# Projection weights asked for behind the first blank rows, a clearing moved from GpSimd to VectorE, and fourteen unread products ahead of the first softmax scores

### Which function is being tuned?

```python
logits = jnp.einsum('bsd,de->bse', context, Wg) + bg
scores_topk, idx_topk = jax.lax.top_k(logits, K)          # K = 2 of 8 experts
weights = jax.nn.softmax(scores_topk, axis=-1)
...
y = jnp.einsum('bsef,efd->bsed', h, W2) + b2              # h = relu(x W1 + b1), per expert
out = jnp.einsum('bsed,bse->bsd', y, combine)
```

```python
scores = jnp.einsum('bhqd,bhkd->bhqk', q, k) / math.sqrt(d_k)
attn = jax.nn.softmax(scores, axis=-1)
ctx = jnp.einsum('bhqk,bhkd->bhqd', attn, v)
```

### What does the change do?

There are three edits.

1. SyncE asks for `context_wk` and `context_wv` right behind `blank_rows(0)`, ahead of chunks 2 to 7 and of `blank_rows(1)` to `(4)`.
2. The clearing of the part of `xn` moves from GpSimd's list to the head of VectorE's. TensorE's wait for GpSimd's constants moves from the head of its list into `rank`, for group 0.
3. In the stream phase's opening TensorE does 8 products of the kind of `fill` behind turning chunk 0, and 6 behind turning chunk 1, into the bank `psm`. The 14 at item 4 stay.

```diff
                 if c == 1:
                     sp.wait_ge(cleared.sem, cleared.done(0))
                     blank_rows(0)
+                    for n, p in enumerate(projections):
+                        sp.dma_start(wk[:, cols(n, D)], p.w_k).then_inc(weights_in.sem, 16)
+                        sp.dma_start(wv[:, cols(n, D)], p.w_v).then_inc(weights_in.sem, 16)
...
             for g in range(1, len(FRONT)):
                 blank_rows(g)
-            for n, p in enumerate(projections):
-                sp.dma_start(wk[:, cols(n, D)], p.w_k).then_inc(weights_in.sem, 16)
-                sp.dma_start(wv[:, cols(n, D)], p.w_v).then_inc(weights_in.sem, 16)
...
         def _(pool):
             pool.memset(k.eps[:], EPS).then_inc(eps_ready.sem, 1)
-            pool.memset(k.xn[:].rearrange("p s n -> p (s n)")[:, :opened_by(*FRONT[0]) * TPB * DW].bitcast(F32), 0.0) \
-                .then_inc(cleared.sem, 1)
...
             pe.wait_ge(loaded.sem, loaded.done(1))
-            pe.wait_ge(pair.ready.sem, pair.ready.done(0))
...
+            dve.memset(k.xn[:].rearrange("p s n -> p (s n)")[:, :opened_by(*FRONT[0]) * TPB * DW].bitcast(F32), 0.0) \
+                .then_inc(cleared.sem, 1)
             dve.wait_ge(loaded.sem, loaded.done(1))
             dve.wait_ge(pair.ready.sem, pair.ready.done(0))
...
     def rank(self, pe, g, ps):
         W = FRONT[g][1] * self.E
+        if g == 0:
+            pe.wait_ge(self.ready.sem, self.ready.done(0))
         pe.wait_ge(self.picked.sem, self.picked.done(g))
...
-    FILL_AT, FILL = 4, 14
+    FILL_AT, FILL, OPENING = 4, 14, (8, 6)
...
-            def fill():
-
-                norm_bank()
-                for _ in range(FILL):
-                    pe.matmul(psn[:], k.context[:, 0, 0, :], k.context[:, :TPC, 0, :], start=True, stop=True)
+            def fill(bank, count):
+
+                for _ in range(count):
+                    pe.matmul(bank[:], k.context[:, 0, 0, :], k.context[:, :TPC, 0, :], start=True, stop=True)
...
                 if n == FILL_AT:
-                    fill()
+                    norm_bank()
+                    fill(psn, FILL)
...
-            turn_norm(before, "before", 0)
-            turn_norm(before, "before", 1)
+            for c in range(2):
+                turn_norm(before, "before", c)
+                fill(psm, OPENING[c])
```

More of the change, by code:

```diff
@@ L222, in _ @@
                     blank_rows(0)
+                    for n, p in enumerate(projections):
+                        sp.dma_start(wk[:, cols(n, D)], p.w_k).then_inc(weights_in.sem, 16)
+                        sp.dma_start(wv[:, cols(n, D)], p.w_v).then_inc(weights_in.sem, 16)
+                    for n in biased:
+                        sp.dma_start(bk[:, n:n + 1], projections[n].bias_k).then_inc(weights_in.sem, 16)
+                        sp.dma_start(bv[:, n], projections[n].bias_v.rearrange("d o -> (d o)").partition_broadcast(128)) \
+                            .then_inc(weights_in.sem, 16)
             for g in range(1, len(FRONT)):
                 blank_rows(g)
-            for n, p in enumerate(projections):
-                sp.dma_start(wk[:, cols(n, D)], p.w_k).then_inc(weights_in.sem, 16)
-                sp.dma_start(wv[:, cols(n, D)], p.w_v).then_inc(weights_in.sem, 16)
[L228 to L231, removed]
             for n, (by_column, _) in enumerate(turned_bias):
```

### Where does the old version spend its time?

The page is one execution under the profiler, slowest core; times in us unless marked ns, Lnnn a source line. Parts: engine busy times, 40 slices in busy tenths (PEclk is TensorE's granted clock), DMA queues, the critical chain, the costliest instruction groups (busy, mean ns, idle before and its releaser), DMA issues. The chain is left out here.

```text
span 1938.2 us, 35944 instructions
## 1 busy us (share of the span) xinstructions
PE 1491.5 (77%) x10667; PEld 1252.0 (65%) x10667; DVE 1065.7 (55%) x3300; ACT 993.5 (51%) x2139; POOL 949.8 (49%) x1319
## 2 busy tenths in 40 slices
PE   3559954699994278888401993899999999899987
PEld 3349954488994167777401993577777776788865
DVE  4612227553223567776510223578877888565677
ACT  2324437464333477887400442467777665566643
POOL 4645533583552321210075555468544376475766
PEclk9679975799997589999555996599999999899999
DMA  6458841213763133231032653444333345376622
GB/s 257 146 175 233 233 127 62 91 45 116 215 214 123 64 84 99 85 90 44 1 113 91 219 191 100 127 126 132 110 98 99 104 125 189 118 209 180 195 71 74
DMA packets 207682, 250.68 MB, mean 129 GB/s; under 512 B 34752, under 2 KB 159056, under 8 KB 206736
## 3 DMA queue, kind: packets, MB, share of 16 engines
q1 hardware_dynamic: 186128, 203.89, 35.2%
q0 software_dynamic: 21376, 44.61, 6.9%
HBM read 152.25 MB, written 96.14 MB: 128 GB/s over the span
## 5 line engine op out<-in xcount | busy, mean ns | idle before, releaser
L1312 POOL DMA_INDIRECT out_rows<-m_yr,ids x220 | 210.5, 957 | 240.1 <-DVE ids L1490 196.0
L1436 ACT ACTIVATE m_hf<-m_psu,m_b 128x256 f32<-128x256 f32 x284 | 116.7, 470 | 290.9 <-PE m_psu L1381 290.8
L1394 PEld LDWEIGHTS m_psy<-m_raw,m_hf 128*128 128x128 f32 x1760 | 213.3, 192 | 5.5
L1394 PE MATMUL m_psy<-m_raw,m_hf 128*128 128x128 f32 x1760 | 213.8, 275 | 0.0
L1381 PE MATMUL m_psu<-m_xt,m_raw 128*128 128x256 f32 x880 | 211.9, 384 | 2.2 <-DVE m_xt L1479 1.2
L3565 DVE TENSOR_REDUCE a_mx<-a_pss 128x4 f32<-128x512 f32 x256 | 172.8, 678 | 43.5 <-PE a_pss L3308 39.9
L3478 ACT ACTIVATE Y<-a_psx 128x512 f32<-128x512 f32 x256 | 151.2, 598 | 64.4 <-PE a_psx L3325 56.1
L1381 PEld LDWEIGHTS m_psu<-m_xt,m_raw 128*128 128x128 f32 x880 | 161.0, 193 | 20.9 <-issue 3.1
L878 POOL DMA_INDIRECT in_rows<-Y,sent_to x128 | 136.2, 1064 | 70.6 <-issue 37.8
L3325 PEld LDWEIGHTS a_psx<-a_stat,a_ring 128*128 128x128 f32 x1024 | 155.8, 205 | 22.2 <-issue 11.1
L3325 PE MATMUL a_psx<-a_stat,a_ring 128*128 128x128 f32 x1024 | 164.6, 285 | 0.7 <-ACT a_stat L3470 0.2
(11 more groups left out here) (477 smaller groups left out, 3523.2 us busy)
## 6 DMA issues: line engine op xcount, KB each, us to landing
m_raw<-in_L0x_w SPq DMA_DIRECT2D x39, 512.0 KB
m_raw<-in_L0f_w SPq DMA_DIRECT2D x39, 512.0 KB
select<-in_rows SPq DMA_DIRECT2D x110, 136.0 KB
last_rows<-xn SPq DMA_DIRECT2D x24, 512.0 KB, 5.4
a_ring<-mov_long SPq DMA_DIRECT2D x384, 32.0 KB
a_stat<-stat_long SPq DMA_DIRECT2D x48, 256.0 KB
m_xr<-last_rows SPq DMA_DIRECT2D x96, 128.0 KB
out_rows<-m_yr SPq DMA_DIRECT2D x96, 128.0 KB
```

What stands on the lines that cost most here:

```text
L1312: pool.indirect_dma_start(k.out_rows[:], bass.IndirectOffsetOnAxis(ap=k.ids[:, n:n + 1], axis=0), yr[:, b % OUT, i], None).then_inc(y_out[ ...
L1394: last = pe.matmul(psy[b % 2][:, D * i:D * i + D], hf[:, b % 2, f * B + D * i:f * B + D * i + D], raw[:, v, UP + f * D:UP + f * D + D], st ...
L1436: last = act.activation(hf[:, b % 2, part], psu[b % 2][:, part], func, bias=b1[:, v, f:f + 1])
```

### What were the times without the change?

| | us |
|---|---|
| median of the runs shown | 1941.54 |
| the profiled execution | 1939.91 |
| its span | 1938.2 |
| TensorE busy | 1491.5 (77%) |
| VectorE busy | 1065.7 (55%) |
| ScalarE busy | 993.5 (51%) |
| GpSimd busy | 949.8 (49%) |

### Faster or slower?

The edit saved 0.72% of the run time.

| | before | after |
|---|---|---|
| median of 20 runs each, same chip, us | 1941.99 | 1928.20 |
| lowest and highest run, us | 1929.05 to 1957.69 | 1918.24 to 1942.83 |
| the profiled execution, us | 1939.91 | 1921.19 |
| its span, us | 1938.2 | 1919.3 |
| 17th send of GpSimd starts, us | 49.04 | 34.77 |

The ratio of the times is 0.9928, with a 95% interval from 0.9903 to 0.9954: 13.8 us less, between about 9 and 19. The forecast was 1927, 13.3 us less.

The account below looks back on a forecast made before the run. No single engine was taken to fill the span; GpSimd's sends, with a 13.87 us hole, end the opening phase. 12.9 + 0.4 = 13.3 us off 1939.9 gave 1926.6, stated as 1927 us, range 1914 to 1937.

Parts of the forecast that it names:

- The weights' move: Opening phase: with the weights asked for earlier, TensorE's wait goes and VectorE starts group 2 12.9 us earlier.
- The reserve of 6 us: Opening phase: the weights land some 6 us before TensorE needs them, at about 18.7 us.
- Rival C: Opening phase: the weights still take 17.5 us and land late, at 22.1 us; time 1930 us, chance 0.08.
- The early start: Opening phase: group 0 starts 0 to 0.8 us earlier, part lost again at group 1; 0.4 us taken, halfway.
- What GpSimd takes: Opening phase: GpSimd's sends take the whole gain of 13.3 us, the seventeenth starting near 35.7 us.
- the limit that the prediction gave as 14.7 us: Opening phase: most gain possible if GpSimd itself bounds, 13.87 us of hole plus 0.8 us of early start.
- From the phase to the end: Rest of the kernel: the 13.3 us won in the opening phase come off the whole time, giving 1926.6 us.
- Clearing on VectorE: Start of the kernel: VectorE clears in 2.5 us, as long as GpSimd takes, while otherwise idle; cost 0.
- The unread products: Stream phase's opening: eight cost 3.2 us and six 2.4 us, both inside holes; cost 0, gain 0, bounds 0 and 15.5.
- a granted clock of 1.00 at items 1 to 3: Stream phase: sign that the forecast is wrong; it expected 0.50 from 1225 - 13 us to item 4.
- rival B: Stream phase: the unread products raise the clock and it lasts through the hole, 15.5 us more; 1911 us, chance 0.06.
- Rival E: Item 4: after the shift the fourteen products don't raise the clock, costing 23 us and more; over 1950 us, chance 0.02.

Follow-up runs that it names:

- weights_only: Kernel before with only the two weight transfers moved right behind the first blank rows; ratio 0.9957.
- weights_mid: Changed kernel with the weights asked for behind all chunks but ahead of the later blank rows; ratio 0.9962.
- no_opening: Changed kernel without the 8 and 6 unread products at the start of the stream phase, the fourteen at item 4 kept; ratio 0.9934.
- opening_only: Kernel before with only the 8 and 6 unread products added at the start of the stream phase; ratio 0.9996.
- lift_item1: no_opening with the fourteen unread products at item 1 instead of item 4; ratio 0.9949.
- no_item4: Changed kernel without the fourteen unread products at item 4, the 8 and 6 kept; median 1937.08 us, ratio 0.9997.

### Why the prediction came out, step by step

**The weights' move: 12.9 us forecast, right.** `weights_only` gives it by itself. VectorE's group 2 begins at 23.77 us there, 13.1 us before the kernel before. `context_wv` landed before 18 us, TensorE did not wait for it, and group 2's scores in the changed kernel came at 23.02 us, at the early edge of the 23 to 24 forecast. The reserve of 6 us was also right (17.91 less 11.9), and `weights_mid` shows what lies past it. Rival C's premise, that `context_wv` takes 17.5 us from the new place too, fell: 7.0 us.

**The early start: 0.4 us forecast; 0.77 where it arises, 0.3 where it would count.** I took half because group 1's ranks stand behind products that wait for later chunks. They did not wait: TensorE's group 1 scores moved from 15.16 to 14.40 us, released by VectorE's first scores, not by a transfer. So the reason for halving was wrong. But in the nine profiles with this edit TensorE's first scores lie between 4.78 and 5.26 us, and at the next phase's first send the middle one of the seven with both edits is 0.3 us ahead of `weights_only`, less than executions differ by. That 0.4 lies near this is luck.

**What GpSimd takes: 13.3 us forecast; 14.3 at the seventeenth send and 14.8 at the next phase in this profile, 13.2 to 14.3 and 13.2 to 14.8 over the seven profiles with both edits.** The forecast lies inside. In this profile two things came on top. One is the early start. The other I had not costed: VectorE's group 2 itself became shorter. The instruction that writes `sent_to` for it started at 48.08 us before, 11.25 us behind the scores, and starts at 33.70 now, 10.68 behind them, and the two waits of 0.58 and 0.39 us that stood at its second pair of subtractions are not there now. In `no_opening` they were there again (0.32 and 0.39 us), group 2 took 11.37 us, and the seventeenth send waited 0.76 us for it. In the changed kernel's profile the sends so reached the limit that the prediction gave as 14.7 us, where GpSimd itself bounds; in such an execution any further gain in this phase would have to come out of the sends.

**From the phase to the end: nearly whole.** Set side by side instruction by instruction, VectorE and ScalarE in the profile after are 14.5 us ahead at 150 us, 14.2 at about 690 us and 13.6 to 13.9 from 900 to 1240 us. Then the lead grows to 21.0 us between 1262 and 1280 us, where the profile of before was still at 0.50 and that of after at 1.00, and ends at 18.9. That growth is the earlier rise, which `weights_only` and `no_opening` show without the unread products and `opening_only` without the other two edits. In the seven profiles with both of those edits the lead over the profile of before is 12.2 to 14.5 us at 150 us, and up to 3 us of it are gone by 1240. So the opening phase accounts for the size of the median's 13.8 us; that nothing of the stream phase's clock is in it is not shown.

**Clearing on VectorE: cost 0, right.** It takes 2.55 us against GpSimd's 2.59 for the same memset; the first blank rows are asked for 0.46 us later, which nobody waits for. GpSimd's constants run beside it at their old durations (its last one, of 128x128, 0.20 us in both cases). The Trainium skill (SBUF — State Buffer, "Who interferes with whom") says that a VectorE instruction with at most one source in SBUF, outside the modes in which it uses two ports, does not contend with GpSimd; the trace agrees by these durations.

**The unread products: cost 0 and gain 0, right in sum, wrong in the reasons.** Two steps of the working fell. I said that the raised clock would fall in item 0's hole of 3.2 us. It fell earlier, behind the idle time of 2.58 us between the two turnings, while the six products were running; what I had as the cause of the fall is taken up below. And I said that the busy stretch behind the hole does not raise the clock, "as they don't today". I had one execution to go by. Of the ten profiles in which nothing stands in the hole and items 1 to 3 are as before, seven rose by themselves 23 to 25 us behind the hole, in the middle of item 2 (the changed kernel among them), and three did not: two rose in the fourteen products at 42 us, one, without those, at 63. So "a granted clock of 1.00 at items 1 to 3", which I had set down as a sign against me, did come, and it isn't rival B's: kernels without the opening products show it as well. What tells the two kinds of execution apart I did not find; PE is busy for all but about 0.85 us in both. Six of the seven have the weights moved, and one of the three has: whether the move makes the early rise likelier, ten executions do not say.

How idle time and the clock go together was less plain than I took it to be. The idle stretches of 2.58, 2.77 and 2.78 us at the raised clock each had a drop in them or within 1.2 us behind them. But I had concluded from a single hole, at 59.6 us, that the clock must fall in a hole of this length, and the same trace has another that says the opposite. TensorE waits 2.92 us for a transfer (`a_stat`) at the raised clock, and keeps it (columns as in the earlier trace rows):

```profile
767.10:770.00 2.90, 0.01 (x1) 0.00 (x0) 0.70 (x2) 0.86 (x2) 0.00 (x0) 1.00 0.72 149
770.00:774.00 4.00, 3.93 (x28) 3.60 (x28) 3.40 (x7) 2.42 (x4) 0.24 (x1) 1.00 0.10 23
```

All fourteen profiles have this wait: in nine, at 2.26 to 3.16 us, the clock stayed, in five, at 3.08 to 3.59 us, it fell.

The Trainium skill (TensorE: Matmul & The Clock Gate, "Why this matters for your kernels"), which I had weighed there, is borne out in part. Its second half, that a gap between bursts brings the clock down, fits the drops just told and not the waits that kept it. Its first half, that continuous work brings the full clock, came 23 to 63 us late in nearly unbroken work in small products, and not at all in the 30 unbroken us of `no_opening` shown above; the measurement decides.

**Rival B** fails in the strong form too: with its hole filled, the clock fell at the next, 2.77 and 2.78 us for ScalarE, in both profiles of that kind. Its price was about right: in `lift_item1`'s profile a rise that came 10.5 us behind the hole and lasted added 13.5 us of lead by 1280 us. **Rival E** had the right place and too high a price: without any lift at item 4 the kernel loses some 13 us and not 23, because the items do raise the clock by themselves in the end; and with the fourteen it did not occur.

### What carries over to other kernels?

A small transfer that a later step needs belongs ahead of the large ones that nobody waits for yet: look for the last-landing input of the first wait, and at what was asked for before it. Once the hole it made is gone, read what the next engine does end to end, and read it in several executions: here one profile gave the early start 0.8 us and the middle of seven 0.3. Where products are added to lift the clock, look at several executions before crediting or blaming them, list each run's mean granted clock beside its time, and see whether the edit moves that mean by itself.

### What was not expected of the hardware?

- The rise of the granted clock in the same sequence of instructions came 23 to 25 us behind the hole in seven executions and 42 and 63 us in others, with TensorE busy for 96 to 99% of each of those stretches.
- A lift by products can arrive when it is of no use: behind eight products of 3.76 us in all the clock rose 0.4 us after the last had ended, in 2.58 us of idle time, and fell 1.2 us after the work had resumed.
- TensorE can be busy without a break and stay at the lower level: in `no_item4` for all of 1600 to 1650 us, at 0.50. And it can idle for 2.9 us at the upper level and keep it, as in the kernel before at 767 us.
- The scatter of one kernel goes with the mean granted clock of the run: 0.861 to 0.875, 1.7 us for each 0.001, 2.4 us left of 7.3.
